# Stacks stored in rows of three parts, routing split over two parts of a program, and work moved between ScalarE, VectorE and GpSimd in an expert layer

### Which function is being tuned?

```
x = x + retention(layernorm(x), ctx, ctx)
x = x + fp8_linear(layernorm(x)) + bias
x = x + cross_attention(layernorm(x), ctx)
h = layernorm(x)
logits = h @ router_weight.T + router_bias
topk_logits, topk_idx = top_k(logits, 4)
combine[n, topk_idx] = softmax(topk_logits)
gate, up = split(h @ gate_up_proj.T + gate_up_bias)       # per expert
gate, up = min(gate, 7), clip(up, -7, 7)
act = (up + 1) * gate * sigmoid(1.702 * gate)
out = act @ down_proj.T + down_bias
x = x + sum over experts of out * combine
```

### Which lines change?

The stacks lie in DRAM as rows of three parts, so a store writes the high part twice by one transfer and a stack is read by 4 transfers instead of 12. Ranking and weighing of the experts are steps of the first part for the first three batches, and of the second part for the last one; the small constants are loaded in the first part as one array. In the second part the first block is always the first expert's, its rows are listed after that expert's one-hot product, and the experts' rows are listed in four groups. ScalarE reads gate and up from the PSUM banks with the bias added; VectorE cuts them, and also makes the low half that GpSimd made. Share and bias of a block are picked by a product with a one-hot row instead of a register. Rows are gathered into four buffers instead of three. The list `ORDER` is laid out anew with the added steps. The core of the diff:

```diff
+def choose_experts(dve, done, logit, before, tmp, chosen):
+
+    above, equal, rank, top, expo = tmp
+    square = lambda a: a.rearrange("p t (i j) -> p t i j", i=E)
+    this, other = logit[:, :, :, None].to_broadcast([P, T, E, E]), logit[:, :, None, :].to_broadcast([P, T, E, E])
+    dve.tensor_tensor(square(above), other, this, ALU.is_gt)
+    done(dve.tensor_tensor(square(equal), other, this, ALU.is_equal))
+    done(dve.tensor_tensor(equal, equal, before.rearrange("p i j -> p (i j)")[:, None, :].to_broadcast([P, T, E * E]), ALU.mult))
+    done(dve.tensor_tensor(above, above, equal, ALU.add))
+    done(dve.tensor_reduce(rank[:], square(above), AX.X, ALU.add))
+    done(dve.tensor_scalar(chosen.rearrange("p e t -> p t e"), rank[:], TOPK - 0.5, None, ALU.is_lt))
+    done(dve.tensor_reduce(top[:], logit, AX.X, ALU.max))
+    done(dve.tensor_tensor(expo[:], logit, top[:, :, None].to_broadcast([P, T, E]), ALU.subtract))
+
+
+def weigh_experts(dve, done, tmp, chosen, combine):
+
+    expo, total = tmp[4], tmp[3]
+    done(dve.tensor_tensor(expo[:], expo[:], chosen.rearrange("p e t -> p t e"), ALU.mult))
+    done(dve.tensor_reduce(total[:], expo[:], AX.X, ALU.add))
+    done(dve.reciprocal(total[:], total[:]))
+    done(dve.tensor_tensor(expo[:], expo[:], total[:, :, None].to_broadcast([P, T, E]), ALU.mult))
+    done(dve.tensor_scalar(combine, expo[:], 1 / (WS * WS), None, ALU.mult))
...
-    stack0_d = dram("stack0_d", (2, 2, D, S), F16)
-    stack1_d = dram("stack1_d", (2, 2, D, S), F16)
+    stack0_d = dram("stack0_d", (2, D, 3, S), F16)
+    stack1_d = dram("stack1_d", (2, D, 3, S), F16)
...
+            def high_and_low(stack, w, half, tile, done):
+
+                rows = stack[w].rearrange("(f p) j n -> f p j n", f=2)[half]
+                high = tile[0][:, half, None, :].to_broadcast([P, 2, S])
+                sp.dma_start(rows[:, 0:2] if w == 0 else rows[:, 0:3:2], high).then_inc(done, 16)
+                sp.dma_start(rows[:, 2 if w == 0 else 1], tile[1][:, half, :]).then_inc(done, 16)
+
+            def heads_of(stack, w, g, n, par):
+
+                return stack[w].rearrange("(g q r d) j n -> g r (d j) q n", g=n, r=2, d=HD)[g, par]
...
             def stack0(b, half):
                 sp.wait_ge(st0_out[half], (b + 1) * 4 * 16)
                 need(sp, r_sc, b * 16 + half * 8)
-                for w, par, j, hl in to_stack():
-                    row = par * ROW + j * HD
-                    dst = (sq0 if w == 0 else kz0)[row:row + HD]
-                    sp.dma_start(dst, part(stack0_d, w, hl, half, par)).then_inc(st0_in, 16)
+                for w in range(2):
+                    for par in range(2):
+                        dst = (sq0 if w == 0 else kz0)[par * ROW:par * ROW + KR]
+                        sp.dma_start(dst, heads_of(stack0_d, w, half, 2, par)).then_inc(st0_in, 16)
...
+            def share_store(b, _):
+                sp.wait_ge(weigh_step, (b + 1) * WEIGH_STEPS)
+                sp.dma_start(xr_d.rearrange("(b t p) d -> b p t d", b=B, t=T)[b][:, :, D:],
+                             combine[:, b * T:(b + 1) * T, :]).then_inc(share_out, 16)
...
+            def choose(b, _):
+                dve.wait_ge(rt_ok, b + 1)
+                need(dve, weigh_step, b * WEIGH_STEPS)
+                done, count = counted(choose_step, b * CHOOSE_STEPS)
+                tiles_ = slice(b * T, (b + 1) * T)
+                choose_experts(dve, done, logit[:, tiles_, :], route_const["before"], tmp, chosen[:, :, tiles_])
+                assert count[0] == (b + 1) * CHOOSE_STEPS
+
+            def weigh(b, _):
+                dve.wait_ge(rt_exp, b + 1)
+                done, count = counted(weigh_step, b * WEIGH_STEPS)
+                tiles_ = slice(b * T, (b + 1) * T)
+                weigh_experts(dve, done, tmp, chosen[:, :, tiles_], combine[:, tiles_, :])
+                assert count[0] == (b + 1) * WEIGH_STEPS
...
-        GX = 3
+        GX = 4
         HOT = 4
-        before, upto = sb("before", [P, E, E]), sb("upto", [P, E, E])
-        lower, tiles_before, ones = sb("lower", [P, P]), sb("tiles_before", [P, P + E]), sb("ones", [P, 1])
-        token, spare, filled, block_no = sb("token", [P, NT]), sb("spare", [P, 2 * E]), sb("filled", [P, E]), sb("block_no", [P, NB])
-        bias_d = sb("bias_d", [P, E, D])
-
-        above, equal = (raw[:, i * NT * E * E:(i + 1) * NT * E * E].rearrange("p (t i) -> p t i", t=NT) for i in range(2))
-        low_no = raw[:, 2 * NT * E * E:3 * NT * E * E].bitcast(F16).rearrange("p (l t) -> p l t", l=P)
+        GROUPS = ((0, 1), (1, 2), (2, 4), (4, E))
+        LAST = slice((B - 1) * T, B * T)
...
-            for dst, name in ((before, "before"), (lower, "lower"), (tiles_before, "tiles_before"), (token, "token"),
-                              (filled, "filled"), (upto, "upto"), (block_no, "block_no"), (high_no, "high_no"),
-                              (low_no, "low_no"), (spare, "spare")):
-                sp.dma_start(dst[:], t[name]).then_inc(const_in, 16)
+            sp.dma_start(high_no, t["high_no"]).then_inc(no_in, 16)
+            sp.dma_start(low_no, t["low_no"]).then_inc(no_in, 16)
             sp.dma_start(flat(bias_d), t["L1_ffn_down_proj_bias"].rearrange("e d -> (e d)")[None, :]
-                         .to_broadcast([P, E * D])).then_inc(const_in, 16)
-            sp.wait_ge(rt, RT_STEPS)
-            sp.dma_start(xr_d.rearrange("(t p) c -> p t c", p=P)[:, :, D:], combine[:]).then_inc(share_out, 16)
+                         .to_broadcast([P, E * D])).then_inc(bias_in, 16)
+            sp.wait_ge(rt, CHOOSE_STEPS + WEIGH_STEPS)
+            sp.dma_start(xr_d.rearrange("(t p) c -> p t c", p=P)[:, LAST, D:], combine[:, LAST, :]).then_inc(share_out, 16)
...
             def unit(n):
-                act.wait_ge(gate_ok, n + 1)
+                i, half = n // 2, n % 2
+                act.wait_ge(bias_put, i + 1)
+                act.wait_ge(gate_mm, n + 1)
                 need(act, prod_ok, n - 1)
-                act.activation(glu[:, n % 2, :], gate[:, n % 2, :], ACT.Gelu_apprx_sigmoid, scale=1 / WS).then_inc(glu_ok, 1)
+                for q in range(2):
+                    cols, it = slice(q * ROWS, (q + 1) * ROWS), 2 * half + q
+                    ins = act.activation(glu[:, half, cols], gu_ps[:, 2 * half, cols], ACT.Gelu_apprx_sigmoid,
+                                         bias=bias_now[:, i % 2, it:it + 1], scale=1 / WS)
+                ins.then_inc(glu_ok, 1)
+                act.wait_ge(up_mm, n + 1)
+                for q in range(2):
+                    cols, it = slice(q * ROWS, (q + 1) * ROWS), 2 * half + q
+                    ins = act.activation(up[:, half, cols], gu_ps[:, 2 * half + 1, cols], ACT.Identity,
+                                         bias=bias_now[:, i % 2, 4 + it:5 + it])
+                ins.then_inc(up_ok, 1)
+
+            def high_half(n):
...
             take_x(0)
+            unit(0)
+            high_half(0)
+            unit(1)
+            take_x(1)
+            high_half(1)
             for i in range(NB):
-                if i == 0:
-                    unit(0)
-                    unit(1)
-                    take_x(1)
                 if i + 1 < NB:
                     unit(2 * i + 2)
-                if i + 2 < NB:
-                    take_x(i + 2)
-                if i + 1 < NB:
+                    high_half(2 * i + 2)
                     unit(2 * i + 3)
+                    if i + 2 < NB:
+                        take_x(i + 2)
+                    high_half(2 * i + 3)
                 scale_y(i)
...
-            def low_half(n):
-                pool.wait_ge(h_hi, n + 1)
-                pool.tensor_tensor(h16[1][:, n % 4].rearrange("p i r -> p (i r)"), prod[:, n % 2, :],
-                                   h16[0][:, n % 4].rearrange("p i r -> p (i r)"), ALU.subtract).then_inc(h_lo, 1)
...
-            low_half(0)
-            low_half(1)
             for i in range(NB):
-                if i + 1 < NB:
-                    low_half(2 * i + 2)
-                    low_half(2 * i + 3)
...
+            def take_rows(g):
+                first, last = GROUPS[g]
+                dve.wait_ge(rows_mm, last)
+                dve.tensor_copy(rows[:, first * HI:last * HI], dn_ps[:, g % 2, first * HI:last * HI]).then_inc(rows_ok, 1)
+                dve.wait_ge(rows_ok, g + 1)
+
+            def lay_table():
...
+                dve.tensor_tensor(share_of[:], gx[:, i % GX, :, D:], hot[:, i, None, :].to_broadcast([P, 2, E]),
+                                  ALU.mult).then_inc(share_of_ok, 1)
+                dve.wait_ge(share_of_ok, i + 1)
+                dve.tensor_reduce(share[:, i, :], share_of[:], AX.X, ALU.add).then_inc(share_ok, 1)
...
             def put_bias(i):
                 need(dve, up_ok, 2 * (i - 1))
-                dve.tensor_copy(bias_now[:, i % 2, :], bias16[:, bass.ds(regs[2, i], 1), :].rearrange("p o j -> p (o j)")).then_inc(bias_put, 1)
```

(116 more changed lines are left out.)

370 lines of the change are left out of this document (183 added, 187 removed), and 48 rows, old and new, of the table ORDER.

### Where does the old version spend its time?

How to read it: one execution, slowest core, us unless ns; L and a number is a source line. 1 busy time by engine, 2 the same in 40 slices (tenths; PEclk the granted TensorE clock), 3 DMA queues, 4 the chain that set the end, 5 groups by cost and what they waited for, 6 DMA issues and landing times. The chain is left out here.

```text
span 1093.9 us, 18426 instructions
## 1 busy us (share of the span) xinstructions
PE 784.3 (72%) x6136; PEld 497.2 (45%) x6136; DVE 677.0 (62%) x1274; ACT 421.4 (39%) x713; POOL 379.4 (35%) x339
## 2 busy tenths in 40 slices
PE   0673465688878889877888143988788887888874
PEld 0442232234234334322233032777667776777763
DVE  4536556876688678778862192665556655656563
ACT  1111301462446254756773102444334443344432
POOL 5004003000301000100100003577767777677775
PEclk9885666888689889986765656999999999999997
DMA  7311342022111321253450301233333233333333
GB/s 244 106 38 49 108 115 77 30 87 75 54 59 47 115 59 35 78 180 111 137 174 1 124 5 31 36 52 55 54 47 57 51 56 54 48 56 51 56 55 35
DMA packets 72008, 79.40 MB, mean 73 GB/s; under 512 B 14192, under 2 KB 65136, under 8 KB 71792
## 3 DMA queue, kind: packets, MB, share of 16 engines
q1 hardware_dynamic: 56944, 57.14, 16.7%
q0 software_dynamic: 14976, 21.10, 11.9%
HBM read 53.03 MB, written 25.17 MB: 71 GB/s over the span
## 5 line engine op out<-in xcount | busy, mean ns | idle before, releaser
L1481 PE MATMUL gu_ps<-xt,w 128*128 128x256 f16 x1872 | 213.7, 275 | 5.9 <-issue 3.0
L1481 PEld LDWEIGHTS gu_ps<-xt,w 128*128 x1872 | 184.3, 99 | 29.3 <-issue 6.6
L823 DVE TENSOR_REDUCE neg_max<-sc 128x2 f32<-128x1024 f32 x128 | 156.4, 1222 | 60.6 <-PE sc L1032 59.5
L617 ACT ACTIVATE p<-st 128x512 f32<-128x512 f32 x256 | 138.9, 597 | 101.3 <-PE st L1053 101.2
L1415 DVE SCALAR_TENSOR_TENSOR prod<-up,glu 128x512 f32<-128x512 f32 x78 | 77.4, 993 | 105.8 <-issue 104.3
L1263 POOL TENSOR_TENSOR h<-prod,h 128x512 f16<-128x512 f32 x78 | 110.9, 1430 | 70.8 <-ACT h L1220 70.8
L1270 POOL DMA_INDIRECT out<-y,block_rows x78 | 125.4, 1608 | 27.7 <-issue 24.7
L1493 PE MATMUL dn_ps<-w,h 128*128 x936 | 113.5, 280 | 1.1 <-POOL h L1263 1.1
L1257 POOL DMA_INDIRECT gx<-xr_d,block_rows x78 | 90.3, 1158 | 66.9 <-DVE block_rows L1385 48.8
L1493 PEld LDWEIGHTS dn_ps<-w,h 128*128 128x128 f16 x936 | 92.6, 101 | 13.5 <-issue 1.4
L1032 PE MATMUL sc<-kz,sq 48*128 48x512 f16 x256 | 62.7, 459 | 46.5 <-DVE neg_max L823 39.5
(11 more groups left out here) (191 smaller groups left out, 1041.5 us busy)
## 6 DMA issues: line engine op xcount, KB each, us to landing
stack_d<-t SPq DMA_DIRECT2D x32, 128.0 KB, 1.9
raw<-in_gate_up_t SPq DMA_DIRECT2D x4, 1024.0 KB, 5.0
raw_next<-in_gate_up_t SPq DMA_DIRECT2D x4, 1024.0 KB, 5.1
sq<-stack_d SPq DMA_DIRECT2D x48, 64.0 KB, 2.3
kz<-stack_d SPq DMA_DIRECT2D x48, 64.0 KB, 2.3
sq<-stack_d SPq DMA_DIRECT2D x96, 32.0 KB, 1.9
kz<-stack_d SPq DMA_DIRECT2D x96, 32.0 KB, 1.8
ctx_pad<-in_ctx SPq DMA_DIRECT2D x4, 512.0 KB, 4.0
```

What stands on the lines that cost most here:

```text
L617: act.activation(p32[:, n // 2 % RING, 2 * (n % 2) + i, :], st[:, i, :], ACT.Exp, scale=QSCALE).then_inc(s_exp, 1)
L823: dve.tensor_reduce(neg_max[:, qt, :, pair], sc[:], AX.X, ALU.max, negate=True).then_inc(m_max, 1)
L1481: ins = pe.matmul(gu_ps[:, 2 * half + g, q * ROWS:(q + 1) * ROWS], weights(i, wi, slice(col, col + P)), xt[:, i % 2, kd, xi, :], start=(j ...
```

### How fast was the old version?

| what | us |
|---|---|
| median of 3 runs | 1088.47 (1088.35 to 1097.62) |
| the profiled execution | 1095.68 |
| its span | 1093.9 |

### Did it help?

The kernel now needs 5.7% less time.

The changed kernel took 1028.38 us (median of 4, 1026.10 to 1031.03) against 1091.37 us before, a ratio of 0.9428 with a 95% interval of 0.9398 to 0.9458, by which it takes 62 us less. The span of the profiled execution fell from 1093.9 to 1028.7 us.

| stretch | before | after | difference |
|---|---|---|---|
| start to the first instruction of the second part | 615.8 | 620.7 | +4.9 |
| from there to the first gate-up matmuls | 57.1 | 23.6 | -33.5 |
| from there to the end (39 blocks) | 421.0 | 384.4 | -36.7 |

The account below looks back on a forecast made before the run. It took GpSimd to bound the blocks before, and a round of ScalarE and VectorE after. Sum: 1088 - 28 (between the parts) - 19 (blocks) - 4 (attention part) = 1037 us, range 1003 to 1064.

Parts of the forecast that it names:

- What bound a block: In the expert blocks: GpSimd, with four indirect transfers and two slow subtractions a block, sets the 10.33 us of a block.
- The new bound of a block: After the change: one in-order round of ScalarE and VectorE, about 9.8 us; 0.5 us less a block, 19 over 38 blocks.
- TensorE's own round: In the expert blocks: TensorE's own work takes 8.9 us a block, below the 9.8 of ScalarE and VectorE.
- Between the parts: From attention to first block: 28 us less, 12 for transfers, 4 routing operations, 7 compares moved, 5 register loads.
- The first part: Attention part: fewer, larger stack transfers save perhaps 8 us, routing operations moved in cost VectorE some 4; 4 us less.
- The way to be slower: ScalarE and VectorE take 11.3 us a block, 38 more in all; attention loses 5: about 1103 us, slower chance 0.05.

### Why was the prediction right on the time and wrong on what bound the blocks?

**The main cause.** The kernel became 62 us faster for two reasons of nearly the same size. In the traces the 39 blocks became 36.7 us shorter, because the low half of the product left GpSimd and a fourth gather buffer came, either of which breaks a ring, a loop in which each gather waits for work that an earlier gather feeds; and the way from the first part to the first block became 33.5 us shorter. The first part ended 4.9 us later. The ring is shown by changing one thing at a time in the kernel before: with a fourth buffer alone it took 37 us less (ratio 0.9664, 0.9623 to 0.9705), and with the low half moved to VectorE alone 58 us less (0.9472, 0.9435 to 0.9510). With the low half back on GpSimd the changed kernel took 1043.21 us, 15 to 17 us more.

**What bound a block: wrong.** The prediction held that GpSimd's work, four indirect transfers and two slow subtractions, set the 10.33 us of a block. With a fourth buffer GpSimd did the same work and most blocks took 9.07 us, in which it hardly paused: that is its own round. What bound before was a ring: gather, landing, transposes, the turned x, gelu, product, high half, low half, next gather, 10.30 us around in the trace. The forecast saw the transposes' wait of 1.8 us for rows and named the engine that issued the gather late, but did not ask what that engine was waiting for. The timeline had the answer: GpSimd stood idle 1.30 us before the subtraction, for ScalarE.

**The new bound of a block: right kind, too dear.** The forecast took a round of ScalarE and VectorE at 9.8 us, above 8.9 for TensorE, so 19 us less over all blocks. The round does bind, but at 9.13 us. A pair of half-tile evictions had been put at 0.9 us; in the trace the second pair starts 0.71 us after the first and the two pairs end 1.55 us after they began, so eight evictions take about 3.1 us and not 3.6. The pieces that the forecast listed add up, at its prices and with the turned x at 1.0 us, to about 11.7 us and not 9.8, so it had allowed for some overlap without saying which; in the trace the turned x and the first unit's low half run beside other steps. TensorE's own round was too dear as well: with the low half alone moved to VectorE its matmuls ran without a wait and a block took 8.31 us. The average between transposes fell from 10.42 to 9.40 us.

**Between the parts: right, a little small.** The forecast took 28 us off, and the trace shows 33.5: 12.2 for the constants that are no longer waited for, about 4.5 for ranking one batch and not four, and 18.3 on the way from the first compare to the first listing, where the 4.3 us of the table had been left out; the way from the listing to the first gate-up grew by 1.5. These shares are read from the chains of the two traces; the constants and the table were not changed alone. The early start of the first block counts for less than it shows: with all rows listed first the kernel took 1031.72 us against 1028.38, with overlapping intervals, since the first gate-up then comes 8.5 us later but the second block follows after 9.5 us and not 15.3. With all routing back in the second part the kernel took 1038.37 us, 10 more, with intervals that just touch.

**The first part: wrong.** It was to become 4 us shorter, 8 by the stacks less 4 by the added routing steps. Four profiles with the changed first part have their last logits at 612.7 to 620.3 us, three with the old one at 610.1 to 615.3. So nothing was gained. Among the four the earlier end goes with the higher granted clock over the first 600 us (0.80 at 612.7, 0.77 at 620.3), so part of their scatter may be the clock's. Yet stacks in rows of three parts are worth 20 us in the new order of steps (with twelve loads a stack again: 1048.74 us) and about 5 in the old one (ratio 0.9956, 0.9924 to 0.9988). The routing steps did not eat it: without them in the first part the last logits came at 613.8 us. With twelve loads in the new order they came at 637.5, 22 to 27 us later than with twelve loads in the old one. So what is left of the edits there, the new order of steps with the buffers that now share memory and one more load of constants, gave the gain back. Which of these it is stays open; they were not run apart.

**Where the gain stopped short.** The forecast counted the evictions in ScalarE's round and did not ask what the blocks would take without that move. With the low half alone moved to VectorE, in the kernel before, the stretch from the first gate-up to the end took 365.4 us; in the changed kernel it took 384.4, about as long as with the fourth buffer alone (384.7). So other edits to the blocks gave back some 19 us. With gate and up evicted by VectorE again, and ScalarE's steps in their old order, the changed kernel took 1021.72 us (ratio 0.9343, 0.9304 to 0.9381), 7 to 9 us less, and that stretch 378.1. The rest was not run apart; the products and sums that now pick share and bias stand in the way there.

**The way to be slower** that the prediction named was a round of 11.3 us and an attention part longer by 5. No run here had such a round. The first part did end 4.9 us later in the trace, but not by the routing steps.

**Luck in the total.** The forecast of 1037 us lies within 9 us of the measured 1028.38 partly because its misses offset each other: the blocks gained 17.7 us more than forecast and the way between the parts 5.5 more, while the first part fell short by 8.9.

### What carries over to other kernels?

When an engine issues a prefetch late, follow its wait back to the start: if the chain comes back to an earlier prefetch, it is a ring, whose time divided by the blocks it spans is the period, and one more buffer, or one step moved off the issuing engine, breaks it. Then look for the next bound: here it was the issuing engine's own round (9.07 us) after the buffer, and TensorE's (8.31 us) after the step. Sum up the in-order work of each pair of engines that hand tiles to and fro before moving more to one of them, and take the distance between starts, not the durations. An order of steps fitted to one set of transfer times can lose what quicker transfers bring, so judge the two apart.

### What did the runs show of the hardware?

Two kinds of VectorE instructions were stretched until a subtraction of GpSimd on SBUF operands had ended. With four buffers in the kernel before, VectorE's copy of 8 numbers a partition took a median of 3.26 us instead of 0.15. With the low half back on GpSimd in the changed kernel, its cut of 512 numbers took 2.72 us instead of 0.43 in every other block. Each ended within 0.3 us of the end of a subtraction. The Trainium skill, in SBUF — State Buffer, section "Who interferes with whom", has it that a VectorE copy or tensor-scalar operation may enter a mode that needs the port pair shared with GpSimd, and that whoever issues first gets the pair for the whole instruction. The trace agrees in that the cut and the copy, which are of those kinds, stood still until GpSimd was done (2.72 and 3.26 us). On who goes first it is not plain: by the records the copy began 0.41 us ahead of the subtraction (857.21 and 857.62) and still waited for it; an indirect transfer of GpSimd was on record from 856.20 to 858.13, and GpSimd's spans are rough.
